# A two-layer transformer kernel: ranks behind the second output product (layer 1), the routing chain in the next batch (layer 0)

## The chip, the cores and the metric

The kernel runs on one core of one Trainium2 chip (trn2). The metric is the device time of one execution in microseconds. Before the change it is 775.75 us, the median of 3 runs (774.23 to 777.26).

## The reference

Eight sequences (batches) of 256 tokens and 128 features pass through two layers, each with an attention part and a mixture of experts. Each part is fed by a layer norm that is scaled and shifted, and its result is gated and added to x. The parts that matter here:

```python
# layer 0: gated linear attention, 16 heads of 64, then 16 experts of which 8 are mixed per token
scores = sigmoid(x @ gate_w.T);  _, inds = top_k(scores + expert_bias, 8)
combine = scores of those 8, divided by their sum, times 2.826
y = sum over e of combine[e] * (silu(x @ w_gate[e].T) * (x @ w_up[e].T)) @ w_down[e].T   # and a shared expert
# layer 1: linear attention with softmaxes, 8 heads of 64, then 8 experts of which 2 are used per token
q = softmax(q, over the features of a head) * 64 ** -0.5;  k = softmax(k, over the tokens)
out = (v k^T) applied to q, then @ Wo + bo
top 2 of x @ W_router + b_router, softmax over the two; relu(x @ W1[e] + b1[e]) @ W2[e] + b2[e]
```

## The kernel before, in words

Each engine runs its own hand-written list of instructions; semaphores tie them together. The eight PSUM banks are handed out by tables: `filled[k]` counts what TensorE wrote to bank k, `emptied[k]` what was read from it, and `open_bank` waits until a bank is free. The order of the work is the order in which each engine's function is written.

**Layer 0, attention.** A batch has two halves of 8 heads (`half`, 16 halves, `hh` is 0 or 1), and a half has three steps p = 0, 1, 2. `run_halves` writes halves 0 and 1 out, runs twelve in a loop of three rounds, and writes 14 and 15 out. In each step TensorE makes scores (`bank<-Q,KG`, banks 2 and 3), projections for the next half (`bank<-HTB,WAH`, banks 6 and 7 in turn) and outputs (`bank<-PB,V`, banks 4 and 5). VectorE multiplies scores by decays (`weigh`: PB, L1256), gates the finished outputs of the half before (`gate_outputs`: OT, L1263, which frees banks 4 and 5), and copies projections (KG L1236, V L1241). In p = 2 of an `hh == 0` half TensorE makes the output projection of the batch before (`y`, `bank<-WOR,OT`); `add_attention` (TMP, L1275) empties its bank, one of 6 and 7, and the projection `v1` waits for that bank. In p = 2 of an `hh == 1` half the experts are chosen for the batch before: ScalarE makes exp(-logit) (LEFT, L985), and `batch_route` on VectorE is a chain of small operations on 128x32 and less (L1317 to L1335), each of which waits for the one before it (`link`). It ends in COMB, which is read only in the expert stage. In the VectorE list it stands between `weigh` of its own step and `weigh` and `gate_outputs` of the next half. GpSimd masks the decays (DB), adds the squares (HS, BS, SSQ) in p = 0 and raises to powers.

**Layer 1, attention and routing to experts.** `batch(b)` is run for b = -1 to 7. TensorE's list for one batch: transposed k (`kT`, `bank<-IDN,KE`), q projections of the next batch, transposed q (`qT`, `bank<-IDN,QN`), k projections, then `rank`, then the first product `ctx` (`bank<-KT,VV`), v0, the second product `m` (`bank<-WO,CT`), the transposed norm of the batch before (`tr`), v1, the third product `y` (`bank<-MS,QT`), and router logits and transposed tokens (`rt`, `ht`). `rank` gives each token of batch b-2 its place within its expert: products of a triangle of ones (TRI) with the running counts (RUN) and the 0/1 choices (MASK), five small matmuls (`ranks`, L1977, and `rank`, L1984; in the trace `bank<-RUN,TRI` and `bank<-MASK,TRI`). Its bank is that of `qT1`, which ScalarE's copy QT (L1046) frees.
VectorE then reduces the ranks (`reduce_slots`: SLM, SLA, TOPS, SLF). GpSimd makes slots and weights (`slots`: SLF, SLOT, DEN, XD) and sends the rows of batch b-2 to their experts by four indirect DMAs (`send`, L812), two before and two behind its work on q (QN, L842). It also makes the deviations (BRS, L722 and L723) that `batch_normed` (XH, L1301) waits for, and the running counts (`running`).
The last batches end in a tail: `rank` and `reduce_slots` of batch 6, then the norm and routing of batch 7, its ranks, eight indirect DMAs in all; the expert stage starts when the last has landed.

Of the kernel before, what the change touches and what calls it, by code (L numbers as in the profile page):

```python
# [16 lines left out]
P = 128  # L17
# [114 lines left out]
def build(nc, x, misc, wmod, wa, woT, w_ffn0, w_l1, wo1, w_ffn1, b2, out):  # L132
# [13 lines left out]
    with ctx:  # L146
# [140 lines left out]
        LOOPED = 12  # L287
# [21 lines left out]
        U_p1[1] = banks.phase(half_table(1, False, True))  # L309
        t = [use for r in range(4) for use in half_table(r, r % 2 == 0, True, r % 2 == 1)]  # L310
        assert sum(k is not None for _, k in t) % 2 == 0
        U_p1["loop"] = banks.phase(t, LOOPED // 4)
        U_p1[14] = banks.phase(half_table(14, True, True))
# [14 lines left out]
        def batch_table(key, u, proj, norm):  # L328
            here, there = 4 * u, 4 * (1 - u)
            t = [("kT0", here + 2), ("kT1", here + 3)]  # L330
            t += [("q0", there), ("q1", there + 1)] if proj else []
            t += [("qT0", here), ("qT1", here + 1)]
            t += [("k0", there + 2), ("k1", there + 3)] if proj else []
            t += [("rk", here + 1)] if key >= 2 else []
            t += [("ctx", here + 2)]
            t += [("v0", there)] if proj else []
            t += [("m", here + 3)]
            t += [("tr", here + 1)] if norm else []
            t += [("v1", there + 1)] if proj else []
            t += [("y", here)]  # L340
            t += [("rt", here + 2), ("ht", here + 3)] if norm else []
            return [((key, name), k) for name, k in t]
# [133 lines left out]
        def run_halves(eng, half):  # L476


            for n in (0, 1):
                half(n, U_p1[n], 0, n, 0, n, 0, n)  # L480
            with eng.Fori(0, LOOPED // 4) as i:
                if eng is nc.gpsimd:
                    link_pool.loop(i, 4)
                if eng is nc.vector:
                    link.loop(i, 22)
                for r in range(4):
                    half(r, U_p1["loop"], i, 4 * i + (2 + r), 2 * i + (1 + r // 2), r % 2, (1 + r // 2) % 2, 2)
                if eng is nc.gpsimd:
                    link_pool.end(LOOPED // 4)
                if eng is nc.vector:  # L490
                    link.end(LOOPED // 4)
            for n in (14, 15):
                half(n, U_p1[n], 0, n, 7, n % 2, 1, n)
# [158 lines left out]
        def _(pool):  # L652
# [175 lines left out]
            def batch(key, U, i, b, u, tail, proj, norm):  # L828
# [3 lines left out]
                if key >= 2:  # L832
                    running(b - 2)
                    slots(b - 2)
                    pool.wait_ge(emptied[copied[b - 2][0]], copied[b - 2][1])
                    send(b - 2, (0,))
# [9 lines left out]
                if key >= 2:  # L846
                    send(b - 2, (1,))
# [286 lines left out]
        def _(dve):  # L1134
# [177 lines left out]
            def batch_route(key, U, i, c, v):  # L1312

                k = U.bank((key, "rt"))
                dve.wait_ge(emptied[k], U.done((key, "rt"), i))
                left, score, choice = LEFT[:, v, :, :], SCORE[:, v, :, :], CHOICE[:, v, :, :]
                link(dve, nc.vector.tensor_scalar_add(left, left, 1.0))  # L1317
# [20 lines left out]
            def half(key, U, i, n, b, hh, u, at_least):  # L1338
                norm = hh == 1 and at_least >= 2
                for p in range(3):  # L1340
# [3 lines left out]
                    if p == 0 and at_least >= 1:  # L1344
                        gate_outputs(n - 1, 1 - hh)
                    if p == 2 and hh == 0 and at_least >= 2:
                        add_attention(key, U, i, b - 1, 1 - u)
# [28 lines left out]
            batch_statistics(1, 7, 1)  # L1376
            batch_normed(1, 7, 1)
            batch_low(16, U_p1[16], 0, 7, 1)
            batch_route(16, U_p1[16], 0, 7, 1)

# [111 lines left out]
            def batch(key, U, i, b, u, tail, proj, norm):  # L1492
# [16 lines left out]
                if key >= 2:  # L1509
                    reduce_slots(key, U, i, b - 2, u)  # L1510
# [6 lines left out]
                if tail:  # L1517
# [4 lines left out]
                                            ALU.mult).then_inc(emptied[k], 1)  # L1522
                if proj:
                    q_sums(b + 1, v, 0)
                    q_sums(b + 1, v, 1)
                if tail:
# [19 lines left out]
            run_batches(dve, batch)  # L1546
            reduce_slots(8, U_p3[8], 0, 6, 0)
            batch_normed(3, 7, 1)
# [90 lines left out]
        def _(pe):  # L1639
# [162 lines left out]
            def half(key, U, i, n, b, hh, u, at_least):  # L1802
# [4 lines left out]
                if at_least == 2:  # L1807

                    loads = {0: i + 1, 1: i + 1, 2: i + 2, 3: i + 2, 4: i + 2}
                    loads_next = loads[key + 1]  # L1810
# [98 lines left out]
            def batch(key, U, i, b, u, tail, proj, norm):  # L1909
# [27 lines left out]
                if key >= 2:  # L1937
                    rank(key, U, i, b - 2, u)
# [14 lines left out]
                if tail:  # L1953
# [5 lines left out]
                    a.then_inc(filled[k], 1)  # L1959
                if norm:  # L1960
# [16 lines left out]
            def ranks(out_, par, t):  # L1977

                mm(out_, TRI[:, P:2 * P], RUN[:, par, :], True, False)
                if t:  # L1980
                    mm(out_, TRI[:, P:2 * P], MASK[:, par, 0, :], False, False)
                return mm(out_, TRI[:, 0:P], MASK[:, par, t, :], False, True)

            def rank(key, U, i, c, par):  # L1984

                if key >= 3:
                    pe.wait_ge(s_run, c)
                pe.wait_ge(s_mask, c + 1)
                k = open_bank(U, (key, "rk"), i)
                for t in range(TT):  # L1990
                    a = ranks(bank[k][:, E1 * t:E1 * t + E1], par, t)
                a.then_inc(filled[k], 1)
# [18 lines left out]

            rank(8, U_p3[8], 0, 6, 0)
            turn_normed(3, 8, U_p3[8], 0, 7, 1)
# [106 lines left out]
```

## Time and profile before

| | |
|---|---|
| three runs | 774.23, 775.75, 777.26 us |
| the profiled execution | 774.27 us, of which 772.5 us are its span; mean granted TensorE clock 0.927 |
| TensorE (PE) | 666.5 us busy, 86% of the span, 69% of the chain that ended last |
| VectorE (DVE) | 488.3 us, 63%; 15% of that chain |
| ScalarE (ACT) | 358.1 us, 46%; GpSimd (POOL) 257.3 us, 33% |
| stages | layer 0 attention to about 345 us, its experts to 510, layer 1 attention 530 to 656, its tail to 677, its experts to 770 |

How to read it: TensorE's matmuls are pipelined, so their durations overlap and their sum says little; what counts is where TensorE stood still, for whom, and at which granted clock it ran afterwards (1.00 is 2.4 GHz, 0.50 is 1.2 GHz).

### The profile page before, as it was taken

How to read it: one execution, taken by the hardware profiler on the slowest of the kernel's cores; microseconds unless marked ns; L12 is line 12 of the kernel's file. 1: busy time of each engine (PE TensorE's matmuls, PEld its weight loads, DVE VectorE, ACT ScalarE, POOL GpSimd, SP SyncE). 2: the span in 40 equal slices, each digit the busy share in tenths (PEclk: the TensorE clock that was granted, in tenths of full speed). 3: DMA queues.
4: the chain of work that ended last, by engine and by line, in shares of the span. 5: the costliest groups of instructions: out<-in, count | busy, mean ns of one | idle time of the engine just before them, and what ended most of it. 6: DMA issues, size and time to landing. Idle time of an engine off the chain costs nothing.

```text
span 772.5 us, 15240 instructions
## 1 busy us (share of the span) xinstructions
PE 666.5 (86%) x4729; PEld 568.4 (74%) x4729; DVE 488.3 (63%) x1385; ACT 358.1 (46%) x880; POOL 257.3 (33%) x391
## 2 busy tenths in 40 slices
PE   5799989898989898868999999948978887399990
PEld 4667867686867676657888888836878776399990
DVE  6555465646575656445777777796876563447764
ACT  4666574646564655313232222327654552055650
POOL 4124333333342424223000000062255555535651
PEclk9999999999999998977999999977999997589995
DMA  8264333433343533110000000012211300022225
GB/s 312 73 184 102 87 101 87 107 79 99 85 124 69 135 76 82 32 54 12 22 20 20 20 20 20 20 34 93 90 59 60 119 21 22 28 59 75 73 57 173
DMA packets 44739, 58.00 MB, mean 75 GB/s; under 512 B 3464, under 2 KB 38568, under 8 KB 42392
## 3 DMA queue, kind: packets, MB, share of 16 engines
q1 hardware_dynamic: 42424, 52.78, 24.3%
q0 software_dynamic: 2272, 4.69, 1.9%
q8 instruction: 22, 0.36, 0.2%
q14 instruction: 21, 0.17, 0.1%
HBM read 37.79 MB, written 15.47 MB: 69 GB/s over the span
## 4 chain that ended last, share of the span: by engine, by line
PE 69%; DVE 15%; ACT 7%; issue 5%; DMA 2%; POOL 1%; DVEq 1%; ACTq 0%; SPq 0%; POOLq 0%
PE bank L1641 67%; ACT DB L952 2%; DVE XH L1150 1%; ACT TO L923 1%; DVE QM L1441 1%; ACT QT L1046 1%; DVE PB L1256 1%; DVE TOTAL L1334 1%; DVE LEFT L1331 1%; DVE OT L1263 1%; DVE ST L1137 1%; DMA OT<-wmod 1%; ACT Q L923 1%; PE bank L1789 1%; DVE TMP L1275 1%
## 5 line engine op out<-in xcount | busy, mean ns | idle before, releaser
L1641 PE MATMUL bank<-HTB,WAH 128*128 128x256 f32 x512 | 105.1, 301 | 4.7 <-ACT Q L923 3.1
L1256 DVE TENSOR_TENSOR PB<-bank,DB 128x512 f32<-128x512 f32 x96 | 61.8, 685 | 63.0 <-PE bank L1641 61.0
L1641 PEld LDWEIGHTS bank<-HTB,WAH 128*128 128x128 f32 x512 | 80.9, 194 | 21.8 <-issue 7.6
L952 ACT ACTIVATE DB<-NR,NC 128x256 f32<-128x256 f32 (+1 forms) x256 | 93.4, 445 | 3.9 <-DVE PB L1256 3.9
L1641 PE MATMUL bank<-HT,FWH 128*128 128x512 f32 x272 | 92.6, 422 | 0.0
L1021 ACT ACTIVATE SIL<-bank 128x512 f32<-128x512 f32 x68 | 40.5, 597 | 109.8 <-PE bank L1641 109.8
L1400 DVE SCALAR_TENSOR_TENSOR ACC<-bank,COMB,ACC 128x128 f32<-128x128 f32 x256 | 72.0, 344 | 13.0 <-PE bank L1641 11.1
L1641 PEld LDWEIGHTS bank<-FW,HB 128*128 128x128 f32 x544 | 72.2, 194 | 10.3 <-DVE HB L1412 4.0
L1641 PE MATMUL bank<-FW,HB 128*128 128x128 f32 x544 | 72.8, 278 | 3.9 <-DVE HB L1412 3.9
L1641 PE MATMUL bank<-HTB,WAL 128*128 128x256 f32 x256 | 73.2, 286 | 0.0
L1641 PE MATMUL bank<-PB,V 128*64 128x128 f32 (+1 forms) x512 | 53.0, 338 | 15.4 <-DVE OT L1263 13.5
L686 POOL TENSOR_TENSOR FWL<-FW,FWH 128x256 fp32r<-128x256 f32 x17 | 12.5, 733 | 153.0 <-ACT FWH L917 153.0
L1412 DVE TENSOR_TENSOR HB<-SIL,bank 128x512 f32<-128x512 f32 x68 | 46.6, 687 | 21.8 <-PE bank L1641 16.5
L1641 PE MATMUL bank<-Q,KG 64*128 64x128 f32 (+1 forms) x512 | 57.3, 354 | 0.7 <-ACT TO L923 0.7
L873 POOL DMA_INDIRECT result_rows<-YB,XB x39 | 43.1, 1104 | 39.0 <-DVE YB L1602 38.4
L707 POOL TENSOR_TENSOR HS<-SQ 128x512 f32<-128x512 f32 x16 | 20.8, 1303 | 101.0 <-ACT SQ L963 101.0
L1641 PE MATMUL bank<-HT,FWL 128*128 128x512 f32 x136 | 54.4, 400 | 0.0
L1641 PEld LDWEIGHTS bank<-Q,KG 64*128 64x128 f32 x512 | 38.8, 192 | 17.9 <-issue 16.2
L923 ACT ACTIVATE TO<-bank 128x512 f32<-128x512 f32 x32 | 19.1, 598 | 70.7 <-PE bank L1641 70.7
L1641 PEld LDWEIGHTS bank<-HT,FWH 128*128 128x128 f32 x272 | 46.8, 192 | 6.5
L1641 PEld LDWEIGHTS bank<-PB,V 128*64 128x64 f32 x512 | 30.0, 137 | 29.1 <-issue 15.8
L1641 PEld LDWEIGHTS bank<-HTB,WAL 128*128 128x128 f32 x256 | 49.5, 193 | 0.0
(233 smaller groups left out, 1425.1 us busy)
## 6 DMA issues: line engine op xcount, KB each, us to landing
NR<-decay_scratch SPq DMA_DIRECT2D x16, 1024.0 KB, 6.1
expert_rows<-FILL SPq DMA_DIRECT2D x16, 585.0 KB, 8.7
WALL<-w_ffn SPq DMA_DIRECT2D x8, 514.0 KB, 3.8
HTB<-HT SPq DMA_DIRECT2D x16, 256.0 KB, 2.5
FW<-w_ffn SPq DMA_DIRECT2D x17, 192.0 KB, 2.4
XB<-expert_rows SPq DMA_DIRECT2D x39, 65.0 KB, 1.9
GB<-gate_scratch SPq DMA_DIRECT2D x2, 1024.0 KB, 4.9
YK<-result_rows SPq DMA_DIRECT2D x4, 512.0 KB, 5.4
```

What stands on the lines that cost most here:

```text
L686: nc.gpsimd.tensor_tensor(FWL[:, u, :], FW[:, u, 0:2, :].rearrange("p k n -> p (k n)"), FWH[:, u, :].bitcast(F32), ALU.subtract).then_inc( ...
L707: nc.gpsimd.tensor_tensor(HS[:, hh, :], SQ[:, 0, :], SQ[:, 1, :], ALU.add).then_inc(s_hsum, 1)
L873: nc.gpsimd.indirect_dma_start(result_rows[:, :], bass.IndirectOffsetOnAxis(ap=XB[:, k, t, D + 1:D + 2].bitcast(U32), axis=0), YB[:, k, t, ...
L923: nc.scalar.activation(out_, bank[k][:, :], func, scale=scale).then_inc(emptied[k], 1)
L952: a = nc.scalar.activation(DB[:, par, e, wide * x_:wide * x_ + wide], NR[:, hh, h, at:S], ACT.Exp, scale=-1.0, bias=NC[:, c, bass.ds(b, 1) ...
L1021: nc.scalar.activation(SIL[:, k, :], bank[k][:, :], ACT.Silu).then_inc(emptied[k], 1)
L1046: nc.scalar.activation(out_, bank[k][:, :], ACT.Copy).then_inc(emptied[k], 1)
L1137: a = nc.vector.bn_stats(out=ST[:, t, :], in_=X[:, t, :])
L1256: nc.vector.tensor_tensor(PB[:, par, e, :], bank[2 + e][:, :], DB[:, par, e, :], ALU.mult).then_inc(emptied[2 + e], 1)
L1400: a = nc.vector.scalar_tensor_tensor(v, bank[k][:, D * t:D * t + D], COMB[:, GT * g + t, bass.ds(x, 1)], v, ALU.mult, ALU.add)
L1412: nc.vector.tensor_tensor(HB[:, k, :], SIL[:, k, :], bank[2 + k][:, :], ALU.mult).then_inc(emptied[2 + k], 1)
L1641: return nc.tensor.matmul(out_, lhsT, rhs, start=start, stop=stop, **kw)
```

## The change

Layer 0: `batch_route` keeps only its first operation (LEFT + 1); the rest becomes `batch_choose`, which VectorE runs for batch b-2 in p = 2 of the `hh == 0` half of batch b, between `weigh` and `add_attention`. Those of batches 6 and 7 stand in the tail, the former between the statistics of batch 7 and its norm. Since halves 2 and 3 have nothing to choose yet, four halves are written out at either end and eight are looped.
Layer 1: `rank` goes from ahead of `ctx` to behind `m`, into the bank that `ctx` has left, and is three matmuls, two of them over both token tiles at once. `reduce_slots` goes behind the sums of q (behind MS in batch 7). GpSimd makes slots and sends all four DMAs behind its work on q. In the tail the norm of batch 7 stands ahead of the ranks of batch 6.

```diff
-        LOOPED = 12
+        LOOPED = 8
...
-            t += [("rk", here + 1)] if key >= 2 else []
             t += [("ctx", here + 2)]
             t += [("v0", there)] if proj else []
             t += [("m", here + 3)]
+            t += [("rk", here + 2)] if key >= 2 else []
...
                 if key >= 2:
                     running(b - 2)
-                    slots(b - 2)
-                    pool.wait_ge(emptied[copied[b - 2][0]], copied[b - 2][1])
-                    send(b - 2, (0,))
                 if proj:
...
                 if key >= 2:
-                    send(b - 2, (1,))
+                    slots(b - 2)
+                    pool.wait_ge(emptied[copied[b - 2][0]], copied[b - 2][1])
+                    send(b - 2, (0, 1))
...
+                left = LEFT[:, v, :, :]
+                link(dve, nc.vector.tensor_scalar_add(left, left, 1.0))
+
+            def batch_choose(c, v):
+
                 left, score, choice = LEFT[:, v, :, :], SCORE[:, v, :, :], CHOICE[:, v, :, :]
-                link(dve, nc.vector.tensor_scalar_add(left, left, 1.0))
                 link(dve, nc.vector.reciprocal(score, left))
...
+                    if p == 2 and hh == 0 and at_least >= 4:
+                        batch_choose(b - 2, u)
                     if p == 2 and hh == 0 and at_least >= 2:
                         add_attention(key, U, i, b - 1, 1 - u)
...
             batch_statistics(1, 7, 1)
+            batch_choose(6, 0)
             batch_normed(1, 7, 1)
             batch_low(16, U_p1[16], 0, 7, 1)
             batch_route(16, U_p1[16], 0, 7, 1)
+            batch_choose(7, 1)
...
-                if key >= 2:
-                    reduce_slots(key, U, i, b - 2, u)
                 if norm:
                     batch_normed(3, b - 1, v)
...
+                if key >= 2 and not proj:
+                    reduce_slots(key, U, i, b - 2, u)
                 if proj:
                     q_sums(b + 1, v, 0)
                     q_sums(b + 1, v, 1)
+                if key >= 2 and proj:
+                    reduce_slots(key, U, i, b - 2, u)
...
+            batch_normed(3, 7, 1)
             reduce_slots(8, U_p3[8], 0, 6, 0)
-            batch_normed(3, 7, 1)
...
-                pe.wait_ge(s_mask, c + 1)
-                k = open_bank(U, (key, "rk"), i)
-                for t in range(TT):
-                    a = ranks(bank[k][:, E1 * t:E1 * t + E1], par, t)
-                a.then_inc(filled[k], 1)
+                k = open_bank(U, (key, "rk"), i)
+                out_ = bank[k][:, 0:TT * E1]
+                mm(out_, TRI[:, P:2 * P], RUN[:, par, :].unsqueeze(1).to_broadcast([P, TT, E1]), True, False)
+                pe.wait_ge(s_mask, c + 1)
+                mm(out_, TRI[:, 0:P], MASK[:, par, :, :].rearrange("p t e -> p (t e)"), False, False)
+                mm(bank[k][:, E1:TT * E1], TRI[:, P:2 * P], MASK[:, par, 0, :], False, True).then_inc(filled[k], 1)
...
+            turn_normed(3, 8, U_p3[8], 0, 7, 1)
             rank(8, U_p3[8], 0, 6, 0)
-            turn_normed(3, 8, U_p3[8], 0, 7, 1)
```

**VectorE, layer 0, p = 2 of an `hh == 0` half in the loop.** Before:

```order
L1256 TENSOR_TENSOR PB<-bank,DB 128x512 x2
L1271 REGISTER_ALU
L1273 REGISTER_ALU
L1275 ISA
L1275 SCALAR_TENSOR_TENSOR TMP<-bank,SR,GB 128x128 x2
```

With the change (rows in the middle left out, the chain is the one that stood in the `hh == 1` half):

```order
L1259 TENSOR_TENSOR PB<-bank,DB 128x512 x2
L1325 RECIPROCAL SCORE<-LEFT 128x32
L129 REGISTER_ALU
L1326 TENSOR_TENSOR CHOICE<-SCORE,M 128x32
...
L1341 TENSOR_SCALAR TOTAL<-TOTAL 128x2
L129 REGISTER_ALU
L1342 ISA
L1342 TENSOR_TENSOR COMB<-LEFT,TOTAL 128x2x16
L1274 REGISTER_ALU
L1276 REGISTER_ALU
L1278 ISA
L1278 SCALAR_TENSOR_TENSOR TMP<-bank,SR,GB 128x128 x2
```

Ten operations of the chain now stand ahead of TMP, and no longer ahead of the next half's PB and OT.

**TensorE, layer 1, from the k projections of a batch to its third product** (bank 1 is that of `qT1`, bank 2 that of `ctx`). Before:

```order
L1641 MATMUL bank7<-HTB,WLL 128x256
L1641 MATMUL bank1<-RUN,TRI 128x8
L1641 MATMUL bank1<-MASK,TRI 128x8
L1641 MATMUL bank1<-RUN,TRI 128x8
L1641 MATMUL bank1<-MASK,TRI 128x8 x2
L1641 MATMUL bank2<-KT,VV 128x128 x8
```

With the change:

```order
L1654 MATMUL bank7<-HTB,WLL 128x256
L1654 MATMUL bank2<-KT,VV 128x128 x8
L1654 MATMUL bank4<-WLH,HTB 128x512
L1654 MATMUL bank4<-WLL,HTB 128x512
L1654 MATMUL bank4<-WLH,HTB 128x512
L1654 MATMUL bank3<-WO1,CT 128x128 x4
L1654 MATMUL bank2<-RUN,TRI 128x16
L1654 MATMUL bank2<-MASK,TRI 128x16
L1654 MATMUL bank2<-MASK,TRI 128x8
L1802 MATMUL bank1<-IDN,XH 128x128 x2
L1654 MATMUL bank5<-WLH,HTB 128x512
```

The ranks have left the place between `bank7<-HTB,WLL` and `bank2<-KT,VV`, and wait for `ctx`'s copy instead of for `qT1`'s.

**GpSimd, layer 1, one batch.** Before, and with the change:

```order
L804 TENSOR_TENSOR RUN<-RUN,MASK 128x8
L501 TENSOR_TENSOR SLF<-SLA,SLF 128x2
L502 CAST SLOT<-SLF 128x4
L822 TENSOR_SCALAR DEN<-EX 128x2
L823 TENSOR_TENSOR XD<-DEN,MONE 128x2
L824 TENSOR_TENSOR XD<-EX,XD 128x2
L812 DMA expert_rows<-XD,SLOT 18432x130 x2
L842 TENSOR_TENSOR QN<-QE,QS 128x512 x2
L812 DMA expert_rows<-XD,SLOT 18432x130 x2
L722 TENSOR_TENSOR BRS<-BMV,EPS_T 128x2
```

```order
L808 TENSOR_TENSOR RUN<-RUN,MASK 128x8
L843 TENSOR_TENSOR QN<-QE,QS 128x512 x2
L505 TENSOR_TENSOR SLF<-SLA,SLF 128x2
L506 CAST SLOT<-SLF 128x4
L826 TENSOR_SCALAR DEN<-EX 128x2
L827 TENSOR_TENSOR XD<-DEN,MONE 128x2
L828 TENSOR_TENSOR XD<-EX,XD 128x2
L816 DMA expert_rows<-XD,SLOT 18432x130 x4
L726 TENSOR_TENSOR BRS<-BMV,EPS_T 128x2
```

Slots and all four DMAs now stand in one piece between QN and the deviations of the next batch.

## Rows read from the trace of the kernel before

**Rows 1.** Waits of PE, 60 to 352 us: us in total, times, longest.

```profile
PE bank L1641 <- DVE OT L1263: 17.1, 8, 3.6
```

**Rows 2.** Waits of PE, 545 to 705 us.

```profile
PE bank L1641 <- ACT QT L1046: 12.8, 6, 2.7
```

**Rows 3.** Timeline of PE, layer 0: start, us, instruction [idle before <-releaser].

```profile
144.26 1.13 PE L1641 MATMUL bank<-Q,KG 64*128 64x256 f32 x8
...
150.79 1.29 PE L1641 MATMUL bank<-PB,V 128*64 128x256 f32 x8 [1.84 <-DVE OT L1263]
...
165.50 0.50 PE L1641 MATMUL bank<-WAH,HTB 128*128 128x512 f32 x1
...
300.19 1.08 PE L1641 MATMUL bank<-PB,V 128*64 128x256 f32 x8 [1.77 <-DVE OT L1263]
```

**Rows 4.** Timeline of DVE, 140 to 168 us.

```profile
145.40 1.18 DVE L1331 TENSOR_TENSOR LEFT<-LEFT,SCORE 128x32 f32<-128x32 f32 x1
...
164.84 0.61 DVE L1275 SCALAR_TENSOR_TENSOR TMP<-bank,SR,GB 128x128 f32<-128x128 f32 x2 [2.60 <-PE bank L1641]
```

**Rows 5.** Timeline of POOL, 140 to 182 us.

```profile
145.17 1.36 POOL L707 TENSOR_TENSOR HS<-SQ 128x512 f32<-128x512 f32 x1 [3.31 <-ACT SQ L963]
...
168.96 1.29 POOL L707 TENSOR_TENSOR HS<-SQ 128x512 f32<-128x512 f32 x1 [9.35 <-ACT SQ L963]
```

**Rows 6.** Timeline of DVE, 314 to 356 us: first and last of the chain.

```profile
349.04 0.35 DVE L1318 RECIPROCAL SCORE<-LEFT 128x32 f32<-128x32 f32 x1
...
351.44 0.19 DVE L1335 TENSOR_TENSOR COMB<-LEFT,TOTAL 128x32 f32<-128x32 f32 x1
```

**Rows 7.** Windows from TMP to TMP: length, busy PE PEld DVE ACT POOL, clock, DMA.

```profile
88.53:125.19 36.66, 34.45 (x280) 27.15 (x279) 22.58 (x53) 21.49 (x52) 12.28 (x21) 1.00 0.38 99
125.19:164.84 39.65, 37.28 (x280) 29.40 (x279) 22.49 (x54) 21.45 (x52) 12.19 (x21) 0.91 0.35 91
```

**Rows 8.** Timelines of PE and DVE, end of layer 0's attention.

```profile
334.79 5.95 PE L1641 MATMUL bank<-WOR,OT 128*128 128x128 f32 x32 [3.63 <-DVE OT L1263]
...
345.21 0.60 DVE L1301 TENSOR_SCALAR XH<-X,BMV,BRS 128x128 f32<-128x128 f32 x2 [1.08 <-POOL BRS L723]
```

**Rows 9.** Windows of one batch of layer 1 each.

```profile
544.11:556.00 11.89, 11.74 (x91) 10.53 (x89) 9.72 (x27) 7.44 (x19) 3.55 (x6) 1.00 0.29 82
556.00:572.40 16.40, 14.43 (x101) 13.13 (x99) 10.85 (x42) 8.19 (x22) 7.06 (x14) 0.90 0.19 59
...
588.86:604.09 15.23, 13.12 (x101) 11.71 (x100) 10.73 (x41) 8.19 (x22) 8.55 (x16) 1.00 0.22 72
...
621.68:638.54 16.86, 14.73 (x100) 13.33 (x99) 10.73 (x42) 8.19 (x22) 8.86 (x16) 0.90 0.05 16
```

**Rows 10.** Timeline of PE, layer 1, 571 to 590 us.

```profile
579.13 0.39 PE L1641 MATMUL bank<-RUN,TRI 128*128 128x8 f32 x2 [2.00 <-ACT QT L1046]
```

**Rows 11.** Timeline of DVE, batch 1 of layer 1, which has no ranks.

```profile
550.80 0.60 DVE L1301 TENSOR_SCALAR XH<-X,BMV,BRS 128x128 f32<-128x128 f32 x2
...
552.75 0.69 DVE L1520 TENSOR_TENSOR MS<-bank,RK 128x512 f32<-128x512 f32 x1 [1.06 <-PE bank L1641]
...
554.85 0.20 DVE L1451 RECIPROCAL QS<-QS 128x8 f32<-128x8 f32 x1
```

**Rows 12.** Timeline of POOL, layer 1, and (last) its scatters: ns min/median/max, starts.

```profile
554.34 2.05 POOL L842 TENSOR_TENSOR QN<-QE,QS 128x512 f32<-128x512 f32 x2 [3.98 <-DVE QS L1451]
...
641.76 0.19 POOL L722 TENSOR_TENSOR BRS<-BMV,EPS_T 128x2 f32<-128x2 f32 x1 [0.47 <-DVE BMV L1295]
642.03 0.72 POOL L723 TENSOR_TENSOR BRS<-BRS,MHALF 128x2 f32<-128x2 f32 x1
...
645.33 0.20 POOL L501 TENSOR_TENSOR SLF<-SLA,SLF 128x2 f32<-128x2 f32 x1 [2.13 <-DVE SLF L1469]
...
651.87 0.96 POOL L812 DMA_INDIRECT expert_rows<-XD,SLOT  x1 [0.30 <-issue]
...
L812 POOL DMA_INDIRECT expert_rows<-XD,SLOT x32: 954/959/1256, 567.6 to 672.8; - x32
```

More of the change, by code:

```diff
@@ L309, in build @@
         U_p1[1] = banks.phase(half_table(1, False, True))
+        U_p1[2] = banks.phase(half_table(2, True, True))
+        U_p1[3] = banks.phase(half_table(3, False, True, True))
         t = [use for r in range(4) for use in half_table(r, r % 2 == 0, True, r % 2 == 1)]
@@ L312, in build @@
         U_p1["loop"] = banks.phase(t, LOOPED // 4)
+        U_p1[12] = banks.phase(half_table(12, True, True))
+        U_p1[13] = banks.phase(half_table(13, False, True, True))
         U_p1[14] = banks.phase(half_table(14, True, True))
@@ L476, in run_halves @@
         def run_halves(eng, half):
-            for n in (0, 1):
-                half(n, U_p1[n], 0, n, 0, n, 0, n)
+            for n in (0, 1, 2, 3):
+                half(n, U_p1[n], 0, n, n // 2, n % 2, n // 2, n)
             with eng.Fori(0, LOOPED // 4) as i:
@@ L486, in run_halves @@
                 for r in range(4):
-                    half(r, U_p1["loop"], i, 4 * i + (2 + r), 2 * i + (1 + r // 2), r % 2, (1 + r // 2) % 2, 2)
+                    half(r, U_p1["loop"], i, 4 * i + (4 + r), 2 * i + (2 + r // 2), r % 2, r // 2, 4)
                 if eng is nc.gpsimd:
@@ L491, in run_halves @@
                     link.end(LOOPED // 4)
-            for n in (14, 15):
-                half(n, U_p1[n], 0, n, 7, n % 2, 1, n)
+            for n in (12, 13, 14, 15):
+                half(n, U_p1[n], 0, n, n // 2, n % 2, n // 2 % 2, n)
         LINKS = 26
@@ L1806, in half @@
                     pe.wait_ge(emptied[k], U.before(key, k, i))
-                if at_least == 2:
-                    loads = {0: i + 1, 1: i + 1, 2: i + 2, 3: i + 2, 4: i + 2}
-                    loads_next = loads[key + 1]
+                if at_least == 4:
+                    loads_next = i + (2, 2, 2, 3)[key]
                 else:
@@ L1936, in batch @@
                     project1(key, U, i, v, "k1")
-                if key >= 2:
-                    rank(key, U, i, b - 2, u)
                 if tail:
@@ L1959, in batch @@
                     a.then_inc(filled[k], 1)
+                if key >= 2:
+                    rank(key, U, i, b - 2, u)
                 if norm:
@@ L1975, in batch @@
                     route1(key, U, i, b - 1, v)
[L1977 to L1982, printed above, removed]
             def rank(key, U, i, c, par):
```

## The prediction, on record before the result was known

> **What bounds the kernel now.** I read the page first: TensorE is the engine of the chain that ended last. So the question is where it stands still in the two stages that the change touches. The list of waits answers that. In layer 0's attention it waits 17.1 us, eight times, for OT, VectorE's gate on the outputs [rows 1]; in layer 1's attention it waits 12.8 us, six times, for QT, ScalarE's copy [rows 2]. Almost all else in these stages is work. The timelines say why it waits. In layer 0 six of the eight waits stand at the start of an `hh == 0` half, 1.75 to 1.84 us each, 10.7 in all, of which one in the middle and the last are shown [rows 3]: there OT stands behind the chain that chooses the experts. That chain is slow where it stands. One of its 128x32 products takes 1.18 us and ends at 146.58, as GpSimd's addition HS does (146.53) [rows 4, 5]; the last chain of the stage, which nothing stretches, takes 349.04 to 351.63 from SCORE to COMB, 2.59 us for all ten operations [rows 6]. In layer 1 the matmul after the k projections is that of the ranks, and it stands still for 2.00 us until `qT1` is copied out of its bank [rows 10]. The windows tell what such a wait costs besides. From TMP to TMP a batch of layer 0 takes 36.66 us with the clock at 1.00 throughout, and 39.65 where it fell to half after the wait (mean 0.91) [rows 7]; two of the six are of the second kind. In layer 1 a batch without ranks takes 11.89 us, one with ranks and the clock at 1.00 takes 15.23, and others 16.40 and more; the five from 556.00 to 638.54 take 82.54 [rows 9].
>
> **Layer 0, what goes.** After the change OT waits only for PB of its half. Around 150 us: the scores are there at 145.4, PB and OT are two instructions of 0.7 us each, so OT ends near 148.2, and TensorE needs it at 148.95 (150.79 less the wait of 1.84) [rows 3]. So the six waits go, 10.7 us, and with them the cause of the two stretches at half clock, 2 x (39.65 - 36.66) = 5.9 us more, since 2.99 is what one costs by the windows [rows 7].
>
> **Layer 0, what comes.** The chain now stands ahead of TMP, where VectorE was idle for 2.60 us [rows 4], and GpSimd too, for 9.35 us until 168.96 [rows 5], so that nothing stretches it. It needs 2.59, and some 0.3 for the register instructions in the loop and TMP's own, which could be done while it waited: TMP is about 0.3 late. TMP has no slack: it ends at 165.45 and the projection that needs its bank starts at 165.50 [rows 3, 4]. Six batches, 1.8 us lost; between 0 and 0.6 each, the latter if another register instruction of each of the ten links shows.
> At the end of the stage the chain of batch 6 no longer stands ahead of the last OT: of the wait of 3.63 us some 1.5 goes [rows 8], the rest being the squares that OT waits for as well. But the chain is now behind the statistics of batch 7, ahead of XH, for which VectorE waited 1.08 us only [rows 8]; 2.6 - 1.1 = 1.5, and some 0.3 while GpSimd makes the deviations beside it. That is 0.3 lost. One round less of the loop and more code written out: nothing, TensorE's sequencer shows no wait of its own at the boundaries. Sum for layer 0: 10.7 + 5.9 - 1.8 - 0.3 = 14.5 us gained.
>
> **Layer 1, TensorE.** `ctx` needs copies of `kT` alone, and starts where the ranks waited. The 2 us go. Three rank matmuls instead of five, at about 0.22 us each behind one another, are 0.7 us: a batch is 11.89 + 0.7 = 12.6 us. This fits the batch at full clock: 15.23 - 1.96 (its wait) - 0.45 (two matmuls) = 12.8 [rows 9]. ScalarE's copy of `ctx` is waited for as in the batch without ranks, whose 11.89 holds that; nothing new.
>
> **Layer 1, GpSimd.** This is where I expect the next limit. GpSimd now sends all four DMAs in one piece, and only then makes the deviations. A ring closes: deviations 0.99 us [rows 12], XH and RK 550.80 to 551.69 (MS starts at 552.75 after 1.06 idle), 0.89, MS to the second QS 552.75 to 555.05, 2.30 [rows 11], the second half of QN 1.03, slots to the end of the fourth DMA 645.33 to 652.83, 7.50 [rows 12]; sum 12.7, and 0.5 for five hand-overs. Besides, TOPS and SLF of `reduce_slots` now run beside the second QN, on which the next part waits: if QN holds up a small product as HS does [rows 4, 5], slots start 0.5 later. Ring: 13.7 us, above TensorE's 12.6. In batch 1, without ranks, MS ends 9.3 us after the batch's start, just when the third product can start; ranks ahead of that product give the ring 0.7 in hand, once. Five batches: 12.6 + 4 x 13.7 - 0.7 = 66.7, against 82.54: 15.8 us gained. Without the hold it is 17.8; if the ring never binds, 82.5 - 63 = 19.5; if half clock comes back in four batches at 16.40 - 15.23 = 1.2 each, 11.0.
> The Trainium skill, "SBUF — State Buffer", section on the two sides of SBUF, says that VectorE and GpSimd share one pair of ports under an exclusive lock, held for a whole instruction, when VectorE's has two SBUF inputs. HS and the product above agree with it; by it the hold beside QN is certain and not only likely.
>
> **The tail.** The last DMA starts at 672.8 [rows 12] and is out by 673.8, 35.2 us after batch 7 starts. With the ring the deviations of batch 7 stand behind the four DMAs of batch 5, some 0.9 later than now, and the ranks of batch 6 stand behind batch 7's norm and transposes, 0.9 more; the gap of 1.2 us ahead of the last four DMAs closes, which gives 0.9 back. Loss 0.9, between -2 and 2. The expert stages are unchanged.
>
> **Sum.** 14.5 + 15.8 - 0.9 = 29.4. The profiled execution took 774.27, the median of the runs is 775.75, 1.5 more: 744.9 by the former, 746.4 by the latter; I say 746.5. Over 0.5% (3.9 us) is what a measurement of this kernel can tell.
>
> **Rivals.**
> *Faster still.* The hold does not show, the ring stays hidden, and the output projection at the end of layer 0, 5.95 us after the wait [rows 8], gains 2 us by a full clock, an estimate from that duration: 746.5 - 3.7 - 2 = 741. For it: TensorE is nearly never idle, so its clock has no cause to fall. Against it: a wait of 2.8 us ahead of it stays. 0.16.
> *Half clock stays.* Shorter waits replace the long ones and the clock still falls: 5.9 of layer 0 and 4 x 1.2 of layer 1 come back, 757. Against it: batches 0 and 1 of layer 1, with waits of 0.2, ran at 1.00 [rows 9]. 0.1.
> *Scatters stretched a little.* They now run beside VectorE's routing and its q scores. If each waits for one instruction of 0.7 us, the ring takes 2.8 more: 4 x 2.8 = 11, 757. The median of all 32 is 0.96 us [rows 12], though some ran beside that work. 0.07.
> *Slower.* The same place, another size. GpSimd's four scatters stand still while VectorE works, so the ring becomes the sum of both engines. It decides from 33.2 us lost: (775.75 + 3.9 - 746.5) / 16 scatters = 2.1 us more for each, three of VectorE's 0.69-us instructions in a row; the time is then 780. All 32 scatters took 0.95 to 1.26 us [rows 12]. 0.02. The same page of the Trainium skill, in its box on VectorE blocking DMAs, speaks for it: GpSimd cannot write descriptors while VectorE holds the ports, and it gives 620 ns alone against 3100 overlapped; by that the loss is 16 x 2.5 = 40 us, an estimate from that page. The trace does not agree: no scatter took more than 1.26.
> *The wait in layer 0 only moves.* If the chain ahead of TMP were stretched as now (4.9 us instead of 2.6), TensorE would wait 2.3 us there, six times, with half clock after two: 746.5 + 12 + 6 = 764.5. It needs GpSimd's 128x512 additions beside it, and they start at 168.96, after TMP [rows 5]. 0.03.
>
> **How the numbers follow.** The forecast has 0.62, with its own range of 742 to 751. Leaving out the far ends of both sides, 740 to 755 holds 8 in 10. All cases but the slower one are faster by over 0.5%, 0.98; I leave 0.02 of it to no change, for two of the bad cases together (757 and 764.5 add up to 775). So 0.96, 0.02 and 0.02.
>
> **What would show it.** Right: no wait of TensorE for OT of over 1 us from 60 to 310 us, TMP to TMP 35.0 to 35.3 us, clock 1.00; small operations of the chain at 0.19 us but for the last two chains; no wait for QT in layer 1, five batches in 66 to 67 us, BRS waiting behind the fourth scatter and not for BMV. Wrong: a wait for TMP of 2 us; a clock under 1.00 in the loop; scatters above 1.3 us; batches of layer 1 of over 15 us.

## The result, and the profile after

The changed kernel takes 745.29 us, the median of 4 runs (743.94 to 746.82), against 774.99 us for the kernel before in the same session (4 runs, 773.84 to 777.26): a ratio of 0.961, 95% interval 0.958 to 0.964. Six later runs on another chip have a median of 745.62, ratio 0.961 (0.957 to 0.965). The forecast was 746.5, within 740 to 755. The profiled execution took 745.06 us; its page has span and busy time:

```profile
span 743.1 us, 14875 instructions
PE 648.8 (87%) x4697; PEld 552.9 (74%) x4697; DVE 474.8 (64%) x1385; ACT 357.4 (48%) x880; POOL 257.8 (35%) x391
```

The busy time of TensorE fell by 18 us, though only 32 small instructions went (16 matmuls of the ranks, two instructions each). They are worth 3.5 us at full clock; most of the rest is the clock. In the tail of the kernel before, the rank instructions start 0.11 us apart at full clock and 0.21 at half.

**Layer 0.** The waits of TensorE from 60 to 345 us, those of over 1.5 us in all but for ScalarE's Q and VectorE's HB and PB (us in total, times, longest), to be held against [rows 1]:

```profile
PE bank L1654 <- DVE OT L1266: 5.1, 2, 2.8
PE bank L1802 <- DVE XH L1304: 3.2, 1, 3.2
PE bank L1654 <- DVE TMP L1278: 1.7, 4, 0.6
```

The six waits at the head of the `hh == 0` halves are gone; the two left are the last two halves' own. At one such head the product that stood still in [rows 3] (1.84 us, one batch earlier) now follows its neighbour without idle time, and OT, started at 180.75, is done a microsecond before (timelines of DVE and PE):

```profile
180.75 1.28 DVE L1266 SCALAR_TENSOR_TENSOR OT<-TO,bank 128x512 f32<-128x512 f32 x2
```
```profile
183.00 1.08 PE L1654 MATMUL bank<-PB,V 128*64 128x256 f32 x8
```

The chain in its new place, with the product that took 1.18 us in [rows 4] at 0.19, and GpSimd's next addition only after it (timelines of DVE and POOL, same batch):

```profile
156.11 0.34 DVE L1325 RECIPROCAL SCORE<-LEFT 128x32 f32<-128x32 f32 x1
...
157.65 0.19 DVE L1338 TENSOR_TENSOR LEFT<-LEFT,SCORE 128x32 f32<-128x32 f32 x1
...
158.63 0.19 DVE L1342 TENSOR_TENSOR COMB<-LEFT,TOTAL 128x32 f32 x1 [0.16 <-DVE TOTAL L1341]
159.31 0.61 DVE L1278 SCALAR_TENSOR_TENSOR TMP<-bank,SR,GB 128x128 f32<-128x128 f32 x2 [0.49 <-issue]
```
```profile
163.51 1.29 POOL L711 TENSOR_TENSOR HS<-SQ 128x512 f32<-128x512 f32 x1 [9.30 <-ACT SQ L966]
```

**Layer 1.** The waits of TensorE from 515 to 675 us, first three, against [rows 2]. QT is gone from the list; XH, VectorE's norm, stands in its place, over half of it in one wait in the tail (6.0):

```profile
PE bank L2034 <- DMA XB<-expert_rows: 12.2, 1, 12.2
PE bank L1802 <- DVE XH L1304: 10.9, 6, 6.0
PE bank L1654 <- ACT CT L1075: 2.6, 8, 0.9
```

Windows (length, then busy time of PE, PEld, DVE, ACT and POOL, clock, DMA) of one batch of layer 0 from TMP to TMP, and of the first and last batch of layer 1 with ranks, against [rows 7, 9]:

```profile
124.01:159.31 35.30, 34.65 (x281) 27.20 (x280) 20.55 (x53) 21.25 (x52) 12.16 (x21) 1.00 0.40 102
```
```profile
541.37:553.68 12.31, 12.16 (x97) 11.22 (x95) 10.82 (x42) 8.18 (x22) 3.66 (x8) 1.00 0.22 71
...
594.15:607.70 13.55, 12.58 (x96) 11.22 (x95) 10.89 (x42) 8.29 (x22) 9.09 (x16) 1.00 0.06 20
```

The first batch is TensorE's, 12.16 us busy of 12.31. From the second on a batch lasts 13.44 to 13.56 us; in the last of them TensorE is busy for 12.58.

Where the 29.4 us between the two spans (772.5 and 743.1) went, from the starts of the same instructions in both traces:

| stretch | before | after | difference | forecast |
|---|---|---|---|---|
| layer 0, first TMP to the seventh | 225.68 | 210.16 | -15.5 | -14.8 |
| seventh TMP to the first expert product of HB | 38.20 | 39.02 | +0.8 | +0.3 |
| layer 1, five batches with ranks | 82.54 | 66.33 | -16.2 | -15.8 |
| batch 7's start to the last scatter's | 34.25 | 35.25 | +1.0 | +0.9 |
| all the rest | | | +0.5 | 0 |

### The profile page after: what moved, and what is told of

Its sections match the earlier page's. It is cut to its first block, busy times and chain, and to the rows that moved or that the text cites. A ratio compares the mean times of both kernels' runs of the same rounds, so it can differ in the third digit from the quotient of the medians.

```text
span 743.1 us, 14875 instructions
## 1 busy us (share of the span) xinstructions
PE 648.8 (87%) x4697; PEld 552.9 (74%) x4697; DVE 474.8 (64%) x1385; ACT 357.4 (48%) x880; POOL 257.8 (35%) x391
## 4 chain that ended last, share of the span: by engine, by line
PE 64%; DVE 12%; ACT 8%; POOL 6%; issue 6%; DMA 3%; ACTq 0%; DVEq 0%; SPq 0%; POOLq 0%
PE bank L1654 62%; POOL expert_rows L816 4%; ACT DB L955 3%; DVE PB L1259 1%; ACT Q L926 1%; ACT SQ L966 1%; DVE XH L1153 1%; PE bank L1802 1%; DMA OT<-wmod 1%; DMA HTB<-HT 1%; DVE TMP L1278 1%; PE bank L2034 1%; ACT KT L1049 1%; POOL BRS L727 1%; DVE ST L1140 1%
## 5 line engine op out<-in xcount | busy, mean ns | idle before, releaser
L1259 DVE TENSOR_TENSOR PB<-bank,DB 128x512 f32<-128x512 f32 x96 | 61.9, 687 | 79.2 <-PE bank L1654 77.4
L1654 PE MATMUL bank<-HTB,WAH 128*128 128x256 f32 x512 | 103.6, 298 | 4.4 <-ACT Q L926 3.3
L1654 PEld LDWEIGHTS bank<-Q,KG 64*128 64x128 f32 x512 | 38.7, 192 | 17.7 <-issue 16.2
L1128 ACT ACTIVATE HF<-bank,WS 128x128 f32<-128x128 f32 x124 | 35.5, 368 | 23.3 <-PE bank L1654 23.3
```

The source lines that it names most:

```text
L1128: a = nc.scalar.activation(HF[:, j % n, f, :], bank[k][:, BLOCK * h:BLOCK * h + BLOCK], ACT.Relu, bias=weights_of(j)[:, 2 * FT * P + f:2 * ...
L1259: nc.vector.tensor_tensor(PB[:, par, e, :], bank[2 + e][:, :], DB[:, par, e, :], ALU.mult).then_inc(emptied[2 + e], 1)
L1654: return nc.tensor.matmul(out_, lhsT, rhs, start=start, stop=stop, **kw)
```

## The experiments

The theory: (A) in layer 0 the chain was slow because GpSimd's 128x512 additions ran beside it, and OT stood behind it; (B) in layer 1 the ranks' wait for `qT1` went, and a ring (a closed circle of hand-overs between VectorE and GpSimd) now sets 13.5 us per batch. Rivals: the gain of layer 0 is the mere move; the ranks' number matters, not their place; TensorE still sets the batch.
Eleven runs were made, of nine kernels, on three chips. The kernel before had medians of 773.07 us beside the first four below, 771.91 beside the next four and 775.02 beside the last three.

**1 and 2. Either half of the change alone** on the kernel before: the hunks of `batch_route`/`batch_choose`, or those of `rank`, `reduce_slots`, `slots` and `send`.

> The kernel before with the layer 0 part of the change alone. My theory (TensorE waits for OT behind the chain of the choice, and its clock falls after some of these waits): 14.5 us faster than before, about 760.5; from TMP to TMP 34.8 to 35.3 us with the clock at 1.00; waits for QT in layer 1 unchanged, 2.0 to 2.7 us. Rival (the gain of the whole change lies in layer 1 for the greater part): under 10 us.

> The kernel before with the layer 1 part alone. My theory: 15 us faster, about 760; five batches in 66 to 67 us instead of 82.5, each after the first 13.5 us, held by GpSimd's ring; layer 0 as before with six waits for OT of 1.8 us. If the two parts help each other, the two gains add up to less than the 29.7 of the whole; if they are apart, to the same within 2 us.

Layer 0 alone: 759.51 us, ratio 0.983 (0.978 to 0.987), 13.6 us. Layer 1 alone: 756.45, ratio 0.978 (0.973 to 0.983), 16.6 us. Sum 30.2, both together gave 29.7: the halves are additive. No run moves the ranks and leaves GpSimd's slots and scatters (its indirect DMAs) where they were. In the first, the first TMP to the seventh takes 210.1 us, as with the whole change, and TensorE still waits for QT:

```profile
PE bank L1653 <- ACT QT L1050: 13.2, 6, 2.4
```

In the second, the five batches take 66.34 us and the waits for OT remain:

```profile
PE bank L1642 <- DVE OT L1262: 17.8, 8, 3.6
```

**3. Ranks in three matmuls, in their old place.** On the kernel before, `rank` alone:

```diff
-                for t in range(TT):
-                    a = ranks(bank[k][:, E1 * t:E1 * t + E1], par, t)
+                mm(out_, TRI[:, P:2 * P], RUN[:, par, :].unsqueeze(1).to_broadcast([P, TT, E1]), True, False)
+                pe.wait_ge(s_mask, c + 1)
+                mm(out_, TRI[:, 0:P], MASK[:, par, :, :].rearrange("p t e -> p (t e)"), False, False)
+                mm(bank[k][:, E1:TT * E1], TRI[:, P:2 * P], MASK[:, par, 0, :], False, True).then_inc(filled[k], 1)
```

> The kernel before, with the ranks left where they stood and made in three matmuls instead of five, and nothing else. My theory (the place is what counts): the wait for QT stays at 2 us and more, and only the two matmuls go, 0.45 us in each of 7 ranks: 3 us, 772; at most 4 with half clock a little shorter. Rival (the number of matmuls is what the layer 1 part lives on): 8 us or more.

766.25 us (7 runs, 760.3 to 770.04), ratio 0.990 (0.986 to 0.995): 6.8 us by the medians, between what I expected (3) and the rival (8 and more). The five batches give 2.8 (79.74 for 82.54); the same five took 83.1 and 84.2 us in two other kernels that left layer 1 alone (`adds_later` and `l0_only`), so this is known to 1 or 2 us. The wait for QT stays (13.4 us, six times). The surprise is in the tail. Windows from batch 7's start to the last scatter's, the kernel before first, then this one:

```profile
638.54:672.79 34.25, 20.23 (x110) 18.20 (x108) 14.70 (x87) 6.30 (x17) 18.93 (x33) 0.67 0.08 24
```
```profile
637.76:667.65 29.89, 15.76 (x98) 14.36 (x96) 14.70 (x87) 6.31 (x17) 18.84 (x33) 0.75 0.09 28
```

4.4 us less. Three ranks stand in this window, so six matmuls went (12 instructions); at half clock they are worth 2.6 us, where I had counted each pair at its 0.45 of full clock. The rest goes with the clock (mean 0.75 for 0.67): behind the same wait of 2.16 us for QT it stayed at half for 3.4 us here and for 10.2 in the kernel before. Whether that hangs on the fewer matmuls this pair of traces doesn't show; with unchanged layer 1 code the tail took 34.25 us in `adds_later` and 33.64 in `l0_only`. In the batches, place and number both matter: of the 16.2 us some 2.3 (five times 0.45) to 2.8 come with the number alone.

**4. The additions later, nothing else moved.** On the kernel before, GpSimd makes the sum of squares behind the second mask instead of the first:

```diff
                     mask(3 * n + p, (hh + p) % 2, p)
                     if p == 1 and at_least >= 1:
+                        sum_squares(n - 1, 1 - hh)
+                    if p == 1 and at_least >= 1:
                         pool.wait_ge(s_fill, 16 * n)
...
-                    if p == 0 and at_least >= 1:
-                        sum_squares(n - 1, 1 - hh)
```

> The kernel before, with nothing moved on VectorE or TensorE: only GpSimd's additions of the squares (HS, BS, SSQ) stand one mask later in its list, so that they fall behind the chain of the choice. Theory of the ports (the chain is slow because GpSimd's additions hold it up): chain 2.7 instead of 4.9 us, waits of TensorE for OT 0.2 us or none instead of 1.8, gain 10 us and another 4 to 6 of half clock, about 760. Rival (the chain is slow by itself, or the registers of the loop make it so): chain still over 4 us, no gain. A third: the additions now hold up what TensorE needs next (SSQ for the sums of squares), and the wait moves there: gain under 5.

759.66 us, ratio 0.982 (0.978 to 0.987): 13.4 us, the whole gain of layer 0 with the chain where it was. The product takes 0.19 us with HS out of its way (DVE, POOL, the window of that batch, and TensorE's waits for OT):

```profile
144.86 0.19 DVE L1331 TENSOR_TENSOR LEFT<-LEFT,SCORE 128x32 f32<-128x32 f32 x1
```
```profile
147.02 1.29 POOL L707 TENSOR_TENSOR HS<-SQ 128x512 f32<-128x512 f32 x1
```
```profile
124.68:159.98 35.30, 34.38 (x280) 27.05 (x279) 21.61 (x53) 21.34 (x52) 12.04 (x21) 1.00 0.41 102
```
```profile
PE bank L1641 <- DVE OT L1263: 6.9, 3, 3.6
```

Of the three waits left, two are those at the stage's end (2.8 and 3.6 us), the third is 0.4. So (A) holds in its first half: GpSimd's additions made the chain late, and not its length of 2.6 us. That the chain had to move does not follow; either remedy does.

**5. Ranks in five matmuls, in the new place.** On the changed kernel:

```diff
-                mm(out_, TRI[:, P:2 * P], RUN[:, par, :].unsqueeze(1).to_broadcast([P, TT, E1]), True, False)
...
+                for t in range(TT):
+                    out_ = bank[k][:, E1 * t:E1 * t + E1]
+                    mm(out_, TRI[:, P:2 * P], RUN[:, par, :], True, False)
+                    if t:
+                        mm(out_, TRI[:, P:2 * P], MASK[:, par, 0, :], False, False)
+                    a = mm(out_, TRI[:, 0:P], MASK[:, par, t, :], False, True)
```

> The changed kernel with the ranks in their new place, but in five matmuls as before. Ring theory: batches 3 to 6 stay at 13.5 us, since TensorE only waits less for XH; batch 2 takes 0.45 longer (12.75); the total is up by 0.5 to 1.5 us with the tail. Rival (TensorE is the limit there): each batch up by 0.45, the total by 3.

746.07 us, ratio 0.966 (0.961 to 0.971): within the uncertainty of the changed kernel. The first batch with ranks takes 12.76 us (12.31 with three), which is TensorE's price of two matmuls, 0.45; the second 13.12, the later ones 13.45 to 13.58, as in the changed kernel. TensorE has slack there, so it does not set the batch. In the tail the two matmuls more cost 0.84 us (windows of the changed kernel, then of this one):

```profile
607.70:642.95 35.25, 15.82 (x98) 14.51 (x96) 15.08 (x87) 6.31 (x17) 22.54 (x40) 0.69 0.08 27
```
```profile
612.22:648.31 36.09, 18.42 (x110) 16.96 (x108) 15.17 (x87) 6.30 (x17) 22.54 (x39) 0.70 0.08 27
```

TensorE's busy time grows by 2.6 us for the 12 instructions, but only batch 6's ranks hold up the scatters: the first of the last eight starts 26.28 us after the batch's start, here 27.13, and the eight follow one another without a gap in both.

**6. The ring opened.** On the changed kernel the last two scatters of a batch go behind the deviations of the next:

```diff
                     batch_deviations(3, b - 1, 1 - u)
...
+                if key >= 3:
+                    send(b - 3, (1,))
...
-                    send(b - 2, (0, 1))
+                    send(b - 2, (0,))
...
             batch_deviations(3, 7, 1)
+            send(5, (1,))
```

> The changed kernel, with the last two of GpSimd's four scatters of a batch behind the next batch's deviations instead of ahead of them. Ring theory (deviations wait for four scatters, XH for the deviations, and so on round to the scatters): the deviations come 2.5 us earlier, TensorE no longer waits for XH, batches 3 to 6 of layer 1 take 12.3 to 12.5 us instead of 13.5; 4.5 us faster than the changed kernel, about 740.5. Rival (TensorE or VectorE alone sets 13.5): no change in these batches. The tail: last scatter within 1 us of the changed kernel's, counted from batch 7's start.

737.03 us, ratio 0.954 (0.948 to 0.960), some 8 us less than the changed kernel (7.8 and 9.0 less than experiments 7 and 5, which ran beside it), where 4.5 were expected. Windows of its first and its fourth batch with ranks, and of the tail:

```profile
554.81:567.11 12.30, 12.15 (x96) 11.22 (x95) 10.86 (x42) 8.20 (x22) 9.45 (x17) 1.00 0.30 92
...
579.40:592.08 12.68, 12.15 (x97) 11.23 (x96) 10.87 (x42) 8.07 (x22) 9.17 (x16) 1.00 0.46 161
...
604.37:635.19 30.82, 14.31 (x98) 13.21 (x96) 14.92 (x87) 6.30 (x17) 22.73 (x39) 0.72 0.09 31
```

Five batches take 61.9 us for 66.3, and TensorE is busy for all but 0.15 us of a batch of 12.30: now it is the bound (in the fourth it waits 0.5 us for ScalarE's copy CT). The tail gives 4.4 more, 30.82 for 35.25, where at most 1 us was expected. In the three batches in the middle GpSimd's list shows the deviations waiting for VectorE's statistics, not for a scatter:

```profile
585.59 0.19 POOL L726 TENSOR_TENSOR BRS<-BMV,EPS_T 128x2 f32<-128x2 f32 x1 [0.99 <-DVE BMV L1301]
```

(B) is confirmed by 5 and 6 together: two matmuls more cost nothing in the batches that the ring sets, an open ring gives what the ring had cost.

**7. The chain of batch 6 earlier.** On the changed kernel `batch_choose(6, 0)` moves from between statistics and norm of batch 7 to ahead of its `add_attention`.

> The changed kernel, with the chain of batch 6 ahead of the last TMP, where VectorE stands idle for 7 us, instead of ahead of the last XH. My theory: the wait of TensorE for that XH falls from 3.2 to 1.9 us or less, 1.3 to 1.8 us gained, about 743.7. Rival (the stage's end hangs on something else): nothing gained.

744.78 us, ratio 0.966 (0.961 to 0.970), the changed kernel's within the uncertainty. The wait for XH falls from 3.2 to 1.9 us. The profiled span (743.8) shows no gain, but the stretch that the edit touches does. From the eighth TMP to the first expert product of HB (windows of the changed kernel, then of this one):

```profile
326.54:338.15 11.61, 3.45 (x15) 2.29 (x13) 8.07 (x48) 3.59 (x6) 0.89 (x2) 0.70 0.25 90
```
```profile
328.21:338.26 10.05, 3.19 (x15) 2.18 (x13) 6.01 (x32) 3.59 (x6) 0.89 (x2) 0.71 0.29 104
```

1.56 us less at the same clock, within the 1.3 to 1.8 of the forecast. The other traces agree. With the chain ahead of XH it is 11.59 to 11.62 us in three more (layer 0 alone, experiment 6, the repeat in 9; clock 0.68) and 11.19 in experiment 5 (clock 0.80); with the chain early it is 10.05 in the three of experiments 8, 10 and 11. What hides the gain in the total is told below (9 to 11).

**8. All together.** Experiments 6 and 7, and the first two operations of the chain (SCORE and CHOICE) left in the `hh == 1` half.

> All three: scatters split round the deviations, the chain of batch 6 early, and the first two operations of every chain (SCORE and CHOICE) left in the hh == 1 half, in VectorE's idle 1.6 us there, so that TMP is not late. Theory: 4.5 + 1.5 + 2 (six waits for TMP of 0.3 us more than before) = 8 us faster than the changed kernel, about 737. If TMP's lateness does not matter, 739. Rival: the chain's first part now delays PB in the next half, and TensorE waits for OT again, over 0.5 us.

732.36 us, ratio 0.950 (0.945 to 0.955). TMP to TMP takes 34.82 to 35.14 us (34.82 to 35.30 with the change), 0.7 us less in six, where 2 were expected: of four waits for TMP two are left. Of the 13 us against the changed kernel (8 expected, without the tail) 8.8 come from the ring, in batches and tail, 0.7 from the split, and 3.2 from the end of layer 0, 1.6 of them by the chain of batch 6 as in experiment 7.

**9, 10, 11. The changed kernel, this version, and this version with the later additions, on one chip.** The last adds the edit of experiment 4.

> The changed kernel itself, on the chip of the next two, so that differences between the variants are read on one chip. 745 us, ratio to the kernel before 0.961; TensorE waits for OT twice at the end of layer 0's attention, 5.1 us in all.

> The version with the open ring again, for the direct comparison: 13 us below the changed kernel by the runs so far (4.5 in the batches of layer 1, 4.4 in its tail, 2 in the chain split, 2 at the end of layer 0).

> The version with the open ring (732.4 on another chip), and GpSimd's additions of the squares one mask later. In layer 0's loop nothing waits for OT any more, so nothing is gained there; the two OT waits left at the end (2.8 and 2.2 us) go if the additions beside the last two chains and gates are their cause: 3 to 5 us less than the version without it, unless the later sum of squares delays the last norm by as much (its wait ahead of the output gate is the same engine's). If those waits are the squares' own, no change. If the later additions fall beside the moved chain ahead of TMP, TensorE waits there 1 us and more, six times, and it is slower by 6 to 12.

745.62 us (742.52 to 746.58), 733.18 (732.0 to 734.36; ratio 0.947, 0.943 to 0.950) and 733.97 (731.01 to 736.93; ratio 0.947, 0.943 to 0.951). So the version of experiment 8 is 12.4 us below the changed kernel on the same chip. The later additions give nothing on top: the two waits for OT stay at 5.1 us. Their cause is neither chain nor additions: in the first of them OT stands behind the statistics of the norm, in the second VectorE itself waits 1.39 us for ScalarE's squares. In the new place the addition holds up something else (timelines of DVE and POOL with the later additions):

```profile
306.68 2.04 DVE L1307 TENSOR_SCALAR XH<-X,BMV,BRS 128x128 f32<-128x128 f32 x2
```
```profile
307.37 1.27 POOL L711 TENSOR_TENSOR HS<-SQ 128x512 f32<-128x512 f32 x1
```

XH takes 2.04 us and ends (308.72) with HS (308.64); without the edit it takes 1.06. In the six batches before it takes 1.7 us for 0.6, and the first TMP to the seventh 0.8 us longer.
The repeat of the changed kernel shows what hid the gain of experiment 7 in the total. From the seventh TMP to the eighth, the same kernel took 27.41 us in one execution and 29.51 in the other (windows), with the same wait of 2.83 us in it:

```profile
299.13:326.54 27.41, 20.32 (x142) 15.89 (x142) 10.20 (x25) 8.88 (x22) 8.34 (x12) 0.81 0.08 23
```
```profile
299.12:328.63 29.51, 22.44 (x142) 17.31 (x141) 10.19 (x25) 8.87 (x22) 8.34 (x12) 0.71 0.08 21
```

The difference of 2.1 us is TensorE's busy time, by the granted clock; experiment 7 had the low one there (0.71, 29.40 us). A gain of 1.6 us beside it can't be read from the spans of two traces, only from a stretch at the same clock. The version of experiment 8 had 0.87 there in both its executions (25.73 and 25.81 us). Why is not shown, and the same version with the later additions had 0.71 again.

## Why the prediction was right, and where it was not

**Layer 0, what goes: right.** Six waits for OT and both stretches at half clock went; the clock is 1.00 in all six batches. Forecast from TMP to TMP 35.0 to 35.3 us, measured 34.82 to 35.30.

**Layer 0, what comes: right.** TMP "about 0.3 late", six times, 1.8 us; measured 1.7 in four waits, the four of the loop; the two batches written out had none, which fits the register instructions of the loop as its cause. By the windows the lateness cost 1.1: the stretch fell by 15.5, of the 16.6 that went. All small operations of the chain took their 0.19 us, the last two chains' too.

**The end of layer 0: its terms right, the clock left out.** "That is 0.3 lost": measured 0.8 in one execution of the changed kernel and 2.9 in the other. Of the wait for OT 1.4 us went, 3.63 to 2.24 [rows 8] (forecast 1.5). The chain ahead of XH costs 1.56 by experiment 7 (forecast 1.5 and 0.3). That leaves 0.2 lost; the rest is the clock, whose play of 2.1 us between two executions this term had no part for.

**Layer 1, TensorE: right.** "11.89 + 0.7 = 12.6": 12.31 where nothing else binds. Three rank matmuls make the batch 0.42 us longer, not 0.7, though two more make it 0.45 longer by experiment 5: the price per matmul was right, and why the first three add less is not shown.

**Layer 1, GpSimd: the right mechanism, 13.7 us for 13.5.** The ring of one batch, from its first scatter (583.92) to the next one (597.42), timelines of POOL and DVE:

```profile
583.92 1.11 POOL L816 DMA_INDIRECT expert_rows<-XD,SLOT  x1 [0.79 <-ACT KT L1049]
...
587.86 0.96 POOL L816 DMA_INDIRECT expert_rows<-XD,SLOT  x1 [0.31 <-issue]
588.84 0.20 POOL L726 TENSOR_TENSOR BRS<-BMV,EPS_T 128x2 f32<-128x2 f32 x1
...
592.56 2.04 POOL L843 TENSOR_TENSOR QN<-QE,QS 128x512 f32<-128x512 f32 x2 [2.27 <-DVE QS L1462]
594.56 0.38 POOL L505 TENSOR_TENSOR SLF<-SLA,SLF 128x2 f32<-128x2 f32 x1
...
597.42 1.10 POOL L816 DMA_INDIRECT expert_rows<-XD,SLOT  x1 [0.79 <-ACT KT L1049]
```
```profile
589.88 0.60 DVE L1304 TENSOR_SCALAR XH<-X,BMV,BRS 128x128 f32 x2 [1.39 <-POOL BRS L727]
...
590.89 0.69 DVE L1529 TENSOR_TENSOR MS<-bank,RK 128x512 f32<-128x512 f32 x1
...
593.51 0.17 DVE L1479 TENSOR_TENSOR TOPS<-TPM,SLM 128x16 f32<-128x16 f32 x1
...
594.39 0.50 DVE L1547 TENSOR_TENSOR YT<-YT,GB 128x256 f32<-128x256 f32 x1 [0.15 <-DVE YT L1543]
595.04 0.43 DVE L1550 TENSOR_TENSOR X<-X,YT 128x256 f32 x1 [0.15 <-DVE YT L1547]
```

By its legs, from start to start: scatters 4.92, deviations 1.04, XH and RK 1.01, MS and first QS 1.67, both QN 2.00, slots to the first scatter 2.86; sum 13.5. BRS follows the fourth scatter at once and is no longer waiting for BMV, as foretold. Three terms differ. The way from MS on goes through both QN, not through the second QS and one QN: 3.67, not 3.33. The five hand-overs, 0.5 in the forecast, add some 0.2. And **"slots start 0.5 later" by a hold beside QN failed**: TOPS starts 0.95 us after QN, just when its first half ends, and takes 0.17, or 0.21 where it starts 0.09 earlier. The forecast read the kind of conflict rightly, and not the moment at which the two meet. It is met elsewhere, the other way round: SLF takes 0.38 us instead of 0.20 [rows 12] and ends at 594.94, as VectorE's product YT does (594.89); DEN takes 0.27 for 0.22 beside X. In the opened ring YT comes later, SLF takes 0.19 again, and the cast behind it 0.44 instead of 0.19, ending at 567.74 with YT (567.71). The slots' legs are 0.28 longer for it than the 7.50 of the forecast. The errors cancel: 12.7 + 0.34 + 0.28 + 0.2 = 13.5.
A second pair cancels in the five batches (66.7 forecast, 66.3 measured). The first batch and the ring were each shorter than forecast (0.3 once, 0.2 four times), and the "0.7 in hand, once" did not show: the second batch already takes 13.47.
The Trainium skill, "SBUF — State Buffer", section on the two sides of SBUF, has whichever of the two engines starts first keep the shared ports for its whole instruction, when VectorE's reads two inputs from SBUF or runs in a mode that takes both its ports. The rows agree, in both directions: LEFT and XH wait for HS, SLF waits for YT. "By it the hold beside QN is certain" was my reading of it, and wrong: a lock costs only what is left of the other's instruction.

**The tail: right in size, not in its terms.** +0.9 forecast, +1.0 measured. The forecast priced the new order and left out that the ranks have fewer matmuls. With five matmuls the tail takes 34.25 us in the old order and 36.09 in the new one (experiment 5); with three it takes 29.89 (experiment 3, one trace, at a higher clock) and 35.25. So the new order costs 1.8 us where 0.9 was forecast, the fewer matmuls give back 0.8 where nothing was, and the sum fitted by luck. The gap of 1.2 us and the delays of 0.9 were too small a picture: in the new order the norms of batches 6 and 7 stand behind four scatters each. Experiment 6 takes two away from each; TensorE then transposes the norm of batch 6 at 7.5 us after batch 7's start instead of 10.1, and the tail falls by 4.4.

**The rivals.** Half clock did not stay in the batches, and no scatter was stretched by an instruction's length: beside VectorE's work they take 0.95 to 1.11 us and start 1.26 to 1.42 us apart (the very first takes 1.26, and the next starts 1.56 after it, as before the change). The wait did not move to TMP: 0.6 us at most. Of "faster still" the hold stayed away as it says, but the ring did bind, and the output projection took 5.44 us, 0.5 less and not 2. The Trainium skill's trap of VectorE blocking DMAs ("SBUF — State Buffer", section on the two sides of SBUF, 3100 ns for 620) has no trace here: it would have made the ring over 20 us, an estimate from that page's figures. The Trainium skill has them for a copy, in the mode that takes both of VectorE's ports, not for any instruction with two SBUF inputs, so the prediction read it too widely.

## What to carry to other kernels

- A small operation that lasts many times what its like lasts elsewhere points at another engine. Look at what runs beside it on GpSimd, and try first to move that: moving one call did here what moving a chain of ten operations did.
- When a wait goes, look for the closed ring of hand-overs that is the next bound, and add up its legs. If it is longer than the bound engine's work, look for what in it nobody in the ring waits for: two scatters behind the deviations gave 8 us.
- TensorE's waits cost more than they last, where the clock falls behind them; and since it falls after some and not after others, a gain of 1 or 2 us must be read from many runs, or from a stretch between the same two instructions at the same clock.

## What the runs showed of the hardware

- VectorE's 128x32 product took up to 1.33 us beside GpSimd's 128x512 addition, and 0.19 without. XH, which reads one tile from SBUF, was held in the same way (2.04 for 1.06 us). PB and OT, which read a PSUM bank, took 1.27 to 1.29 us for two, beside the addition or not.
- GpSimd's own small operations are held by VectorE's 128x256 products: 0.38 us for 0.19 in the changed kernel, 0.44 for 0.19 with the ring open, in four of seven batches each.
- The clock fell after two waits of 1.8 us of six in the kernel before. After a wait of 2.83 us at the end of layer 0 it stayed at 1.00 in the version of experiment 8 (from 304 to 313 us), and with the same wait in two executions of the changed kernel it was at half for 6.8 and for 10.2 us.
- Two rank matmuls cost TensorE 0.45 us at full clock in a batch that it sets (experiment 5), and six of them 2.6 us at half clock in the tail. Those over both token tiles (128x16) follow one another at 0.11 us an instruction, as those of 128x8 do.
